# A second cross-attention stage run in new engine orders, with its sequence filter applied to four quads at a time instead of two

**Trace summary.** The page is one execution under the profiler, slowest core; times in us unless marked ns, Lnnn a source line. Parts: engine busy times, 40 slices in busy tenths (PEclk is TensorE's granted clock), DMA queues, the critical chain, the costliest instruction groups (busy, mean ns, idle before and its releaser), DMA issues. The chain is left out here.

```text
span 1440.7 us, 37648 instructions
## 1 busy us (share of the span) xinstructions
PE 1145.8 (80%) x14207; PEld 778.4 (54%) x14207; DVE 1047.5 (73%) x4876; ACT 818.1 (57%) x1499; POOL 467.3 (32%) x672
## 2 busy tenths in 40 slices
PE   1779999999994686575957898978898878797855
PEld 0355666666664332231944576766676666675633
DVE  1489787877789679979539978778777869684226
ACT  1366766666662369866525544557566666664441
POOL 0123333333332000000034434445555556554360
PEclk9989999999996798888976657799879999988977
DMA  7101010101000900000000801000000001000010
GB/s 202 26 15 28 16 29 15 29 15 28 22 9 19 99 0 0 0 0 0 0 12 6 129 7 51 7 8 15 15 14 8 22 2 35 2 16 8 10 29 5
DMA packets 74561, 34.46 MB, mean 24 GB/s; under 512 B 47338, under 2 KB 71348, under 8 KB 74388
## 3 DMA queue, kind: packets, MB, share of 16 engines
q1 hardware_dynamic: 74388, 32.14, 10.9%
HBM read 23.55 MB, written 8.59 MB: 22 GB/s over the span
## 5 line engine op out<-in xcount | busy, mean ns | idle before, releaser
L2036 DVE MATCH_REPLACE8 sa_rest<-sa_m,sa_rest 128x64 f32<-128x64 f32 x768 | 150.4, 209 | 0.0
L787 POOL TENSOR_TENSOR at_pr<-at_sd,at_sm 128x512 f32<-128x512 f32 x64 | 66.7, 1042 | 209.1 <-DVE at_sm L862 209.1
L2034 DVE MAX8 sa_m<-sa_rest 128x8 f32<-128x64 f32 x768 | 106.0, 210 | 0.4
L1807 POOL TENSOR_TENSOR sa_rest<-sa_so,sa_rest 128x512 f32<-128x512 f32 x32 | 40.6, 1268 | 184.3 <-ACT sa_rest L1671 96.4
L1564 PE MATMUL sa_ring<-sa_xc,mix_tb 64*64 64x32 f32 (+3 forms) x4096 | 86.1, 258 | 10.9 <-issue 10.8
L642 PEld LDWEIGHTS at_ring<-s_wo,at_ct 128*128 128x128 f32 x512 | 65.2, 199 | 50.0 <-ACT at_vq L683 24.6
L1564 PEld LDWEIGHTS sa_ring<-sa_xc,mix_tb 64*64 64x64 f32 x4096 | 83.0, 163 | 16.0 <-issue 14.4
L642 PE MATMUL at_ring<-s_wo,at_ct 128*128 128x128 f32 x512 | 76.8, 295 | 16.5 <-ACT at_vq L683 11.4
L1586 PE MATMUL sa_d<-g_w,sa_hid 128*128 128x128 f32 x512 | 71.8, 307 | 22.7 <-DVE sa_xq L1933 20.2
L861 DVE TENSOR_REDUCE at_sm<-at_sd 128x8 f32<-128x512 f32 x64 | 43.6, 682 | 63.3 <-ACT at_sd L753 62.9
L1476 PE MATMUL sa_ring<-sa_ht,g_m 128*96 128x512 f32 x128 | 77.8, 741 | 10.8 <-ACT sa_ht L1639 10.8
(11 more groups left out here) (306 smaller groups left out, 3116.9 us busy)
## 6 DMA issues: line engine op xcount, KB each, us to landing
skewed_taps<-g_taps_sb SPq DMA_DIRECT2D x1, 4096.0 KB, 34.8
mix_tb<-skewed_taps SPq DMA_DIRECT2D x16, 256.0 KB, 6.2
out<-g_x SPq DMA_DIRECT2D x16, 256.0 KB, 2.6
at_ctxn<-in_ctx SPq DMA_DIRECT2D x16, 192.0 KB, 2.6
sa_ctxn<-in_ctx SPq DMA_DIRECT2D x16, 192.0 KB
at_mk<-mask_rows SPq DMA_DIRECT2D x16, 128.0 KB, 2.9
at_mk<-mask_rows SPq DMA_DIRECT2D x32, 64.0 KB, 2.9
g_x<-in_x SPq DMA_DIRECT2D x2, 512.0 KB, 6.1
```

What stands on the lines that cost most here:

```text
L787: pool.tensor_tensor(pr[:, n % 2, :, :], sd[:, n % DEEP, :, :], sm[:, n % DEEP, :].unsqueeze(2).to_broadcast([P, 8, SEQ]), ALU.mult).then_ ...
L2034: last = dve.max(m8[:, par, k, k8, :], src[:, k, :])
L2036: last = dve.match_replace(r[:, k, :], m8[:, par, k, k8, :], src[:, k, :], GONE)
```

**Old kernel.**

| what | value |
|---|---|
| median of three executions | 1438.53 us (1435.88 to 1445.72) |
| the profiled execution: its time, its span | 1442.45 us, 1440.7 us |
| TensorE busy over the span | 1145.8 us (80%) |
| VectorE | 1047.5 us (73%) |
| ScalarE | 818.1 us (57%) |
| GpSimd | 467.3 us (32%) |
| the filter's matmuls, L1564 | 4096, first at 846.4 us, last at 1361.3 us |

**Computes.**

```python
def _L1_xattn_ref(x_text, x_vision, ...):        # 4 heads, top 32 of 64 keys
    scores = einsum('bthd,bghd->bhtg', Q, K) / sqrt(DH)      # masked by vision_mask
    topv, topi = top_k(scores, 32); probs = softmax(topv)
    attn_mean = (probs scattered back to 64 keys).mean(axis=heads)
    c_t = einsum('btg,bgd->btd', attn_mean, x_vision @ Wv) * text_mask
    x = layernorm(x_text, g_norm_in, b_norm_in)
    scale_in, shift_in = split(c_t @ W_film_in + b_film_in)
    x = x * (1 + mod_gate * scale_in) + mod_gate * shift_in
    y = s4d(x, ...)                  # per channel: a causal 64-tap filter along the sequence, plus D_skip * x
    scale_out, shift_out = split(c_t @ W_film_out + b_film_out)
    y = y * (1 + mod_gate * scale_out) + mod_gate * shift_out
    xt = x_text + y
    h = gelu(layernorm(xt, g_ffn, b_ffn) @ W1 + b1) @ W2 + b2
    return layernorm(xt + h, g_norm_out, b_norm_out)
```

**Patch.**

`CHUNK` goes from 2 to 4, so a filter matmul carries 16 tiles of a channel instead of 8, and there are half as many chunks; `WIDE` goes from 4 to 2 so that a matmul keeps its 32 columns. All stages behind the filter run four steps later, and the stage has 52 steps instead of 48. Buffers `hq`, `ut` and `xc` grow; `total` shrinks from two buffers to one. On TensorE `front`, `turn`, `mean` and `scores` change places and `back` goes to the end of the step, before the filter. ScalarE copies a filter piece out at the start of the next step instead of in the step in which it is made, and `norm` follows it there. On VectorE the pieces behind the filter (`out_scale` to `first_means`) move from rounds 0 to 5 to rounds 3 to 6, and on GpSimd their `rstd_and_bias` goes behind `weigh`.

```diff
--- before.py
+++ after.py
@@ -1257,9 +1257,9 @@
 
 
 HALVES = 2 * QUADS
-CHUNK = 2
+CHUNK = 4
 FRONT = (("h", 0), ("q", 0), ("q", 1)), (("q", 2), ("q", 3), ("c", 0))
-FIRST_STEP, LAST_STEP = -3, HALVES + 13
+FIRST_STEP, LAST_STEP = -3, HALVES + 17
 
 
 def half_there(x):
@@ -1276,7 +1276,7 @@
     return q if (x - start) % 2 == 0 and quad_there(q) else None
 
 
-FILM_OUT, FILTERED, TURNED, BACK, SECOND, LAST = 7, 8, 9, 10, 11, 12
+FILM_OUT, FILTERED, TURNED, BACK, SECOND, LAST = 11, 12, 13, 14, 15, 16
 
 
 def filter_piece(x):
@@ -1291,12 +1291,11 @@
     for x in range(FIRST_STEP, LAST_STEP):
         odd, piece = x % 2, filter_piece(x)
         q = quad_at(x, TURNED)
-        if q is not None:
-            order.add("turned", q)
         if half_there(x + 2):
             for k in FRONT[odd]:
                 order.add(*k, (x + 2) // 2)
         if q is not None:
+            order.add("turned", q)
             for c in range(4):
                 order.add("hidden", q, c)
         if piece:
@@ -1328,9 +1327,9 @@
     scale = float(1 / np.sqrt(DH1).astype(np.float32))
     GROUPS = 8
     GONE = -2.0 ** 127
-    HQ, UT, XC, CT, RE = 6, 4, 4, 3, 3
+    HQ, UT, XC, CT, RE = 8, 6, 8, 3, 3
     RB, DB = 3, 3
-    WIDE = 4
+    WIDE = 2
     rnum, dnum = evicted_by_scalar(), read_by_vector()
     with ExitStack() as stack:
         m = Memory(nc, stack, "sa")
@@ -1378,7 +1377,7 @@
         nq = m.sb("nq", (P, 2, QT, D))
         nt = m.sb("nt", (P, QN))
         hid = m.sb("hid", (P, 4, QN))
-        total = m.sb("total", (P, 2, QT, D))
+        total = m.sb("total", (P, QT, D))
         stats1, stats2 = (m.sb(n, (P, 2, QT, 6)) for n in ("stats1", "stats2"))
         mv1, mv2 = (m.sb(n, (P, 2, QT, 2)) for n in ("mv1", "mv2"))
         nbf, nbl = (m.sb(n, (P, 2, QT, 1)) for n in ("nbf", "nbl"))
@@ -1593,18 +1592,18 @@
                 q = quad_at(x, FILM_OUT)
                 if q is not None:
                     film_out(q)
+                front(x + 2)
+                turning = quad_at(x, TURNED)
+                if turning is not None:
+                    turn(turning)
+                mean(x - 1)
+                scores(x + 1)
+                attend(x - 1)
+                if turning is not None:
+                    hidden(turning)
                 q = quad_at(x, BACK)
                 if q is not None:
                     back(q)
-                turning = quad_at(x, TURNED)
-                if turning is not None:
-                    turn(turning)
-                front(x + 2)
-                scores(x + 1)
-                mean(x - 1)
-                if turning is not None:
-                    hidden(turning)
-                attend(x - 1)
                 if piece:
                     filter_tokens(*piece)
             steps_of(body)
@@ -1730,33 +1729,32 @@
             def last_norm(q):
                 u = q % 2
                 act.wait_ge(last_rstd, q + 1)
-                t = total[:, u, :, :]
-                apply(t, [total[:, u, k, :] for k in range(QT)], mv2[:, u, :, 1:2], nbl[:, u, :, :]).then_inc(last_ready, 1)
+                t = total[:, :, :]
+                apply(t, [total[:, k, :] for k in range(QT)], mv2[:, u, :, 1:2], nbl[:, u, :, :]).then_inc(last_ready, 1)
 
             def body(x):
-                piece = filter_piece(x)
                 selection(x - 1)
+                piece = filter_piece(x - 1)
+                if piece:
+                    filtered(*piece)
+                turning = quad_at(x, TURNED)
+                if turning is not None:
+                    norm(turning)
                 q = quad_at(x, -2)
                 if q is not None:
                     normed_x(q)
-                turning = quad_at(x, TURNED)
+                front(x + 2)
                 if turning is not None:
                     keep_turned(turning)
                 q = quad_at(x, LAST)
                 if q is not None:
                     last_norm(q)
-                front(x + 2)
                 exps(x)
+                keep_mean(x - 1)
                 take(x + 1)
-                keep_mean(x - 1)
+                keep_attended(x - 1)
                 if turning is not None:
                     gelus(turning)
-                keep_attended(x - 1)
-                if piece:
-                    filtered(*piece)
-                q = quad_at(x, FILTERED)
-                if q is not None:
-                    norm(q)
             steps_of(body)
 
         @block.gpsimd
@@ -1831,7 +1829,7 @@
 
             def weigh(q):
                 pool.wait_ge(last_ready, q + 1)
-                n = total[:, q % 2, :, :]
+                n = total[:, :, :]
                 st.then(pool.tensor_tensor(n, n, g.wide[:, 3:4, :].to_broadcast([P, QT, D]), ALU.mult))
                 st.then(pool.tensor_tensor(n, n, g.wide[:, 4:5, :].to_broadcast([P, QT, D]), ALU.add))
                 xs = g.xq(q).rearrange("p (t d) -> p t d", d=D)
@@ -1847,9 +1845,6 @@
                 q = quad_at(x, 0)
                 if q is not None:
                     norm_in(q)
-                q = quad_at(x, FILTERED)
-                if q is not None:
-                    rstd_and_bias(mv1[:, q % 2, :, :], nbf[:, q % 2, :, :], first_stats, first_rstd, q)
                 q = quad_at(x, SECOND)
                 if q is not None:
                     rstd_and_bias(mv2[:, q % 2, :, :], nbl[:, q % 2, :, :], last_stats, last_rstd, q)
@@ -1859,6 +1854,9 @@
                 q = quad_at(x, LAST)
                 if q is not None:
                     weigh(q)
+                q = quad_at(x, FILTERED)
+                if q is not None:
+                    rstd_and_bias(mv1[:, q % 2, :, :], nbf[:, q % 2, :, :], first_stats, first_rstd, q)
                 if x == FIRST_STEP:
                     consts = Steps(pool, pool_consts)
                     for to, value in ((minus_scale[:, :], -scale), (far[:, :], -128.0),
@@ -1956,14 +1954,14 @@
                 n = dnum("back", q)
                 dve.wait_ge(d_ready, n + 1)
                 dve.wait_ge(resid_ready, q + 1)
-                wait(dve, x_ready, q - 1)
-                dve.tensor_tensor(total[:, q % 2, :, :], dring[n % DB][:, :].rearrange("p (t d) -> p t d", d=D),
+                wait(dve, x_ready, q)
+                dve.tensor_tensor(total[:, :, :], dring[n % DB][:, :].rearrange("p (t d) -> p t d", d=D),
                                   xq[:, q % 2, :, :], ALU.add).then_inc(d_used, 1)
 
             def last_stats_of(q):
                 dve.wait_ge(d_used, dnum("back", q) + 1)
                 for t in range(QT):
-                    last = dve.bn_stats(stats2[:, q % 2, t, :], total[:, q % 2, t, :])
+                    last = dve.bn_stats(stats2[:, q % 2, t, :], total[:, t, :])
                 st.done(last)
                 at["last", q] = st.n
 
@@ -1978,13 +1976,9 @@
 
                 out, back, ahead = quad_at(x, FILTERED), quad_at(x, SECOND), quad_at(x, -3)
                 if i == 0:
-                    if out is not None:
-                        out_scale(out)
                     if back is not None:
                         second(back)
                 if i == 1:
-                    if out is not None:
-                        out_shift(out)
                     if back is not None:
                         last_stats_of(back)
                 if i == 2:
@@ -1994,20 +1988,23 @@
                 if i == 3:
                     inverse(x - 1)
                     if out is not None:
-                        first(out)
+                        out_scale(out)
                 if i == 4:
                     if out is not None:
-                        first_stats_of(out)
+                        out_shift(out)
                     if ahead is not None:
                         stats_of(ahead)
+                    in_scale(x - 2)
                 if i == 5:
                     if out is not None:
-                        first_means(out)
+                        first(out)
                     if ahead is not None:
                         means_of(ahead)
-                    in_scale(x - 2)
+                    in_shift(x - 2)
                 if i == 6:
-                    in_shift(x - 2)
+                    if out is not None:
+                        first_stats_of(out)
+                        first_means(out)
 
             def body(x):
                 if x == FIRST_STEP + 1:
```

**Estimate beforehand.** The prediction saw no full engine in the 18 us steady steps and blamed VectorE's waits on the filter. Steps were to give 79 us and the drain to take back 28, net about 50: 1390 us, range 1360 to 1425.

**Outcome.** Slower: a run takes 3.7% more time than it did.

The changed kernel took 1492.46 us (1482.32 to 1503.97 in four executions) against 1439.31 us: a ratio of 1.0366, 95% interval 1.0273 to 1.0459, so it is slower by 53 us. The profiled execution took 1486.62 us, 44 us more than the one profiled before; its span is 1484.8 us.

What follows compares the result with a forecast made beforehand.

Steps and rivals of the forecast that it cites:

- filter term: TensorE in the steady steps: eight fewer filter pieces at 5.5 us each save about 44 us, 1.4 us a step.
- The step that failed: VectorE's idle time in steady steps: most of 4.1 us a step should go, bringing a step from 18 to 15.4 us.
- the 79 us that the steps were to give: Stage before the drain: 26 steady steps at 18 us become 22 at 15.4 plus four opening steps, 79 us less.
- The four more opening steps: Steps before the filter starts: four more, about 12.5 us each, filled by VectorE, 50 us.
- The drain term: Behind the last filter piece: four quads instead of two, about 14 us of TensorE for each added, 28 us given back.
- The slower way that the prediction named: Steady steps stay at 18 us as waits move to `mean` and `total`: about 1445 us; slower by over 1%, chance 0.05.

**Why the prediction was wrong.**

The prediction was 1390 us, faster by 3%; the measured time is 1492 us, slower by 3.7%.

**The main cause.** The new orders of the four engines, the single `total` buffer among them, cost 75 us; the larger batch does not. With the batch of four quads and the later mixing alone, in the old orders, the kernel took 1416.9 us, 0.984 of the time before; with the orders alone 1494.3 us, 1.037 of it. The largest part that was found is a pair of moves: TensorE's second feed-forward product, `back`, put at the end of its step behind `attend`, and VectorE's pieces behind the filter put into later rounds of the top-32 selection. Undone together in the changed kernel, the pair brought the ratio from 1.037 to 1.018; made alone on top of the batch, it brought it from 0.984 to 1.012. By these ratios that is 27 us one way and 39 the other.

How the pair costs time: VectorE adds the result of `back` in the first round of its next step, and so waited for it (between 900 and 1280 us seven times, 13.6 us in total and up to 5.2 at once, in the changed kernel; eight times, 25.5 us and up to 5.7, with the pair made alone; with it undone the profile names `back` at no wait of VectorE). These waits are part of the cost and not all of it: the last scores were copied 29.9 us earlier with the pair undone and 39.3 us later with it made. That the rest is what each late step hands on to the next, as a longer wait for the sums, is argued: with the pair made alone that wait grew from 39.9 to 62.3 us, but with the pair undone it fell (47.0 to 23.1) while the one for the filter's copies rose (7.9 to 32.4). VectorE does not wait for `back` if TensorE does it at the start of the step; but with `back` alone moved there the kernel took 1516 us, since the PSUM bank it needs is emptied by VectorE in round 4 instead of round 1, and TensorE waited 43.3 us for that between 840 and 1200 us. The Trainium skill's page "Perfetto Trace Analysis", section "Identifying Performance Opportunities", says that one and the same gap coming again and again on the engine that should be saturated can mean too little SBUF or PSUM for the next tile. This run's trace has such a gap, those 43.3 us in six waits, on an engine that was not full (TensorE was busy for 268.7 of the 360 us). With the same three banks it was 9.3 us in five waits once VectorE's rounds were put back too, so here the order in which a bank is emptied decides, and not the number of banks alone.

**Step by step.**

- The prediction's filter term was eight pieces fewer at 5.5 us of TensorE, 44 us. Right: the filter's matmuls went from 4096 to 2048 and their busy time from 86.1 to 40.8 us.
- The step that failed is the next one. The prediction put VectorE's idle time, 4.1 us a step, down to the filter: 38.2 us of waits for the filter's copies and 43.3 us for the sums between 840 and 1200 us. It held that most of this would go with fewer pieces taken out a step later, so that a steady step (from one copy of the scores to the next, with the filter running) would fall from 18 to 15.4 us. The wait for the copies did nearly go (between 900 and 1280 us, where the filter runs in both kernels, from 38.5 to 7.9 us). The wait for the sums did not hang on the number of pieces: it was 40.4 us before, 39.9 with the batch alone and 47.0 in the changed kernel. And waits for the copied scores (4.9 to 21.8 us) and for `back` (none to 13.6) came in, so that VectorE waited 91.3 us in all against 83.8. A steady step took 19.5 us, against 18.3 before; with the batch alone it took 17.3. The step was priced from each engine's work, and the new lists were not followed from engine to engine.
- So the 79 us that the steps were to give came to nothing: the last scores were copied at 1283.4 us, as before at 1282.8. The four more opening steps, taken at about 12.5 us each, were right in kind (they average 13.1 us up to the first copy behind the filter's start), but the steady steps took back what they gave. The old orders with the new batch do give 41.9 us there, about half of what was forecast.
- The drain term was 14 us of TensorE work for each of two quads more, 28 us in all. (The row behind it, 11.3 us of work in 20 us, does not by itself say how much a quad takes.) Measured from the last copied scores to the end of the span, the drain grew by 43.5 us; from the last filter matmul, as the prediction counted, by 47.9 us, 79.4 to 127.3. A quad in the drain is a chain, not work: the second norm waited for GpSimd, which did the reciprocal root for it only behind `weigh`, its last piece for an earlier quad, and `weigh` waits for ScalarE's last norm, which stands behind the gelus. So quads came 17.2 to 17.5 us apart. With that root put back ahead of `weigh` they came 11.4 us apart and the drain fell by 22.5 us, to 178.9 us; the kernel took 1477.9 us, since the last scores were copied 14.9 us later. With the batch alone they came 11.3 to 11.4 us apart and the drain grew by 13.7 us from the last copied scores, 23.8 us from the last filter matmul: in the old orders the 28 us were near, though their reason was not the one that counts.
- The slower way that the prediction named, `mean` waiting for GpSimd and the single `total` holding VectorE, was the right kind of loss. The part with `mean` was not this one: with `scores` ahead of `mean` TensorE's wait ahead of `mean` fell from 28.9 to 3.4 us and the time stayed at 1491 us, because VectorE's wait for `back` took its place. The part with `total` showed once the root was put back (below).

**What stays open.** With the pair and the reciprocal root both put back the kernel took 1446.2 us, ratio 1.008 (1.004 to 1.012). By ratios, of the 0.052 between the changed kernel and the batch alone, the pair is 0.019, the root 0.010, and 0.024, some 34 us, belongs to the moves that are left: the fronts ahead of the transpose on TensorE, ScalarE's order, and `total` with one buffer. They were not taken apart, and taken in another order the shares differ: the pair is 0.027 on top of the batch alone, the root 0.007 in the changed kernel. `mean` ahead of `scores` is hardly among them: with the pair undone, putting it back brought no gain (1.018 and 1.019, each known to 0.007 or 0.008). One part of them is seen: with one buffer, VectorE's `second`, which adds the result of `back` into `total`, waits for `weigh`, 13.6 us between 900 and 1280 us with the pair and the root put back. The two moves of the pair were not priced apart: the later rounds with `back` in its early place is the run of 1516 us, and the late `back` with the old rounds wasn't tried.

**What to carry to other kernels.**

Where several in-order engines pass work around within a step, the sum of each engine's work bounds a step from below and says little of a new order: write the cycle of waits down (who waits for what, and what stands ahead of that on its engine) before pricing it, and price a drain by the chain of one item, not by the work of its busiest engine. When a change mixes a larger batch with new orders, run each alone first: here one was worth 22 us and the other cost 56. And pieces can be tied by a shared buffer, as `back` and `out_shift` by a PSUM bank, so that undoing one alone makes it worse.

**What the runs showed of the hardware.**

Behind a short stop TensorE ran at half its clock. In the changed kernel it was idle for 2.85 us ahead of `mean`, and the 16 score matmuls behind `mean`, started at 1137.16 us, took 3.62 us; 19 us earlier in the same kernel, at 1118.30 us and with no stop ahead of them, such a 16 took 1.95 us, and in the kernel before, after an idle time of 0.72 us, 2.00 us:

```profile
1122.53 2.00 PE L1498 MATMUL sa_s<-sa_ctxt,sa_qm 98*128 98x64 f32 x16 [0.72 <-ACT sa_ctxt L1641]
```

The granted clock, in the last column but two, was 0.53 of full speed around the slow 16 in the changed kernel and 1.00 around those of the kernel before, near the two levels of 1.2 and 2.4 GHz:

```profile
1135.00:1141.00 6.00, 5.60 (x26) 5.61 (x27) 5.88 (x50) 1.05 (x5) 4.50 (x13) 0.53 0.00 0
```

```profile
1122.00:1125.00 3.00, 2.47 (x22) 2.47 (x23) 3.00 (x28) 2.82 (x10) 2.14 (x8) 1.00 0.01 3
```

Over the whole profiled execution the mean granted clock was 0.868 before, 0.863 with the batch alone and 0.854 in the changed kernel. Between 900 and 1280 us it was 0.88, 0.86 and 0.83. How much of the loss this is, no run here separates, but undoing the pair of `back` and VectorE's rounds ended the steps 29.9 us earlier at the same 0.83.
